# Three moves in the head of an attention stage: when the stacks are cleared, in which order two transfers are queued, and where the second-half maxima of the first group are computed

## What was changed

Three things in the head, none in LOOP or END:

1. GpSimd's two memsets of the stacks `sk` and `sq` wait for the semaphore that VectorE raises after normalising the rows, and no longer for the one that says that the reciprocal deviations are ready.
2. In HEAD the first `top` of group 4 stands ahead of the `stack` of group 5; it stood behind it.
3. The 32 LATE products of group 4 and its second `top` no longer stand ahead of group 4's sets. They are spread over sets 0 to 2, and that `top` stands behind set 2. Of group 5, the EARLY products go to sets 3 to 5 (sets 0 to 2 before), the first `top` behind set 6 (set 3 before), and the LATE ones to sets 6 to 10 (sets 3 to 10 before).

```diff
+    def of_group(ahead, shares):
+        return [[(ahead,) + m for m in share] for share in shares]
+
+    SHARES = of_group(1, spread_over(EARLY, SIZES[:3]) + spread_over(LATE, SIZES[3:]))
+    FIRST_SHARES = (of_group(0, spread_over(LATE, SIZES[:3]))
+                    + of_group(1, spread_over(EARLY, SIZES[3:6]) + spread_over(LATE, SIZES[6:])))
+    TOPS = {3: (1, 0), N - 1: (1, 1)}
+    FIRST_TOPS = {2: (0, 1), 6: (1, 0), N - 1: (1, 1)}
...
     def group(g, first=False, ahead=True, nxt=True, tail=False):
+        shares, tops_at = (FIRST_SHARES, FIRST_TOPS) if first else (SHARES, TOPS)
         for i in range(N):
-            share = SHARES[i] if ahead and i < len(SHARES) else []
+            share = [("max", g + m[0]) + m[1:] for m in shares[i]] if ahead and i < len(shares) else []
             cut = len(share) // 2
             yield "scores", g, i, 0
-            for m in share[:cut]:
-                yield ("max", g + 1) + m
+            yield from share[:cut]
             yield "scores", g, i, 1
             yield from weighed(g, i - LAG, first)
...
-            for m in share[cut:]:
-                yield ("max", g + 1) + m
+            yield from share[cut:]
...
             if nxt and i in (0, 1):
                 yield "qk", g + 2, i
             if nxt and i == 1:
                 yield "spill", g + 2
                 yield "stack", g + 2
-            if ahead and i == 3:
-                yield "top", g + 1, 0
-            if ahead and i == N - 1:
-                yield "top", g + 1, 1
+            if ahead and i in tops_at:
+                yield "top", g + tops_at[i][0], tops_at[i][1]
...
     HEAD = Segment([("load",), ("weights",), ("stats",), ("split",), ("norm",)] + X + [("ready",), ("qk", 4, 0), ("qk", 4, 1), ("spill", 4)]
-                   + [("stack", 4)] + VALUES + [("qk", 5, 0), ("qk", 5, 1), ("spill", 5), ("stack", 5)]
-                   + [("max", 4) + m for m in EARLY] + [("top", 4, 0)] + [("max", 4) + m for m in LATE] + [("top", 4, 1)]
+                   + [("stack", 4)] + VALUES + [("qk", 5, 0), ("qk", 5, 1), ("spill", 5)]
+                   + [("max", 4) + m for m in EARLY] + [("top", 4, 0), ("stack", 5)]
                    + list(once(group(4, first=True), {})))
...
                     elif kind == "split":
-                        pool.wait_ge(m1.rstd_ready, 1)
+                        pool.wait_ge(an_ready, 1)
                         pool.memset(sk[:].bitcast(F32), 1.0).then_inc(filled, 1)
                         pool.memset(sq[:].bitcast(F32), 0.0).then_inc(filled, 1)
```

More of the change, by code:

```diff
@@ L1036, in spread_over @@
         return [products[ends[n]:ends[n + 1]] for n in range(len(sizes))]
-    SHARES = spread_over(EARLY, SIZES[:3]) + spread_over(LATE, SIZES[3:])
-    assert len(SHARES) == N - 1
+    def of_group(ahead, shares):
[5 more added lines that the diff above has]
+    FIRST_TOPS = {2: (0, 1), 6: (1, 0), N - 1: (1, 1)}
+    assert len(SHARES) == len(FIRST_SHARES) == N - 1
     TURNS = [(ch, half) for ch in range(KC) for half in range(2)]
```

## What the kernel has to compute

```python
def attn(x, W1, b1, Wp, bp):            # x: (4, 1024, 256), 16 heads of 16
    h = x @ W1 + b1                     # W1: (256, 768)
    h = swapaxes(h.reshape(B, S, 16, 48), 1, 2)
    q, k, v = h[..., :16], h[..., 16:32], h[..., 32:]
    w = einsum('bhqd,bhkd->bhqk', q, k) / 4
    mask = tril(ones((S, S)))
    w = softmax(w * mask - (1 - mask) * 1e6, axis=-1)
    a = einsum('bhqk,bhkd->bhqd', w, v)
    return swapaxes(a, 1, 2).reshape(B, S, E) @ Wp + bp

x = x + 0.5 * ffn(layernorm(x))
x = x + attn(layernorm(x))
x = x + 0.5 * ffn(layernorm(x))
```

## Where the time went without the edit

| what | value |
|---|---|
| time, median of 3 runs (lowest to highest) | 1831.97 us (1829.35 to 1834.77) |
| the profiled execution: its own time, its span | 1833.78 us, 1832.0 us |
| busy: PE, DVE, ACT, POOL | 83%, 68%, 35%, 28% |
| last scatter of the first expert layer on POOL | 522.80 us |
| first transposes of the normalised rows on PE | 558.20 us |
| last qk matmul of group 5, then first maximum of group 4 on PE | 576.37 us, 596.02 us |
| first stack reads of group 4, of group 5 issued | 584.04 us, 605.32 us |
| negated first-half maxima of group 4, negated second-half ones (DVE) | 604.69 us, 624.34 us |
| first scores of group 4 (set 0) on PE | 624.23 us |
| PE busy and granted clock, 596 to 606 us | 8.08 of 10 us, 0.50 |
| PE busy and granted clock, 606 to 624 us | 15.32 of 18 us, 0.50 |
| PE busy and granted clock, 624 to 637 us | 12.59 of 13 us, 0.55 |
| PE busy and granted clock, 641 to 663.5 us | 19.02 of 22.5 us, 1.00 |
| DVE busy, 606 to 624; 624 to 637; 641 to 663.5 us | 17.26; 6.38; 17.96 us |

### Profiler output for the unedited kernel

How to read it: one execution, slowest core, us unless ns; L and a number is a source line. 1 busy time by engine, 2 the same in 40 slices (tenths; PEclk the granted TensorE clock), 3 DMA queues, 4 the chain that set the end, 5 groups by cost and what they waited for, 6 DMA issues and landing times. The chain is left out here.

```text
span 1832.0 us, 31576 instructions
## 1 busy us (share of the span) xinstructions
PE 1523.9 (83%) x10976; PEld 1106.2 (60%) x10976; DVE 1250.5 (68%) x3664; ACT 636.0 (35%) x1092; POOL 507.1 (28%) x457
## 2 busy tenths in 40 slices
PE   4239999999933889898998889988843799999997
PEld 2238999999933434453445444543332699999997
DVE  6667667777533778778777877776358677676763
ACT  2113333333201155544454445434610333333321
POOL 2023445444341012111211121112100344444443
PEclk9559999999976588998799879986965899999999
DMA  5423443343232243342334233423020243443322
GB/s 184 144 73 82 87 88 74 84 93 69 33 72 60 60 101 77 78 86 86 80 72 81 92 81 68 81 65 69 2 96 22 89 94 89 87 88 75 82 47 29
DMA packets 84990, 142.87 MB, mean 78 GB/s; under 512 B 10816, under 2 KB 69056, under 8 KB 81728
## 3 DMA queue, kind: packets, MB, share of 16 engines
q1 hardware_dynamic: 60096, 106.72, 22.0%
q0 software_dynamic: 24768, 34.62, 11.3%
HBM read 94.64 MB, written 50.59 MB: 79 GB/s over the span
## 5 line engine op out<-in xcount | busy, mean ns | idle before, releaser
L1466 ACT ACTIVATE expo_a<-bankB_a 128x1024 f32<-128x1024 f32 (+3 forms) x384 | 299.2, 811 | 305.9 <-PE bankB_a L1400 303.4
L842 ACT ACTIVATE act_f<-up 128x512 f32<-128x512 f32 x256 | 153.4, 599 | 474.7 <-PE up L777 464.4
L1383 PE MATMUL bankA_a<-sk_a,sq_a 63*128 63x512 f32 (+3 forms) x768 | 252.3, 464 | 62.3 <-DVE first_top_a L1531 20.3
L795 PE MATMUL down<-w_hi,h_hi 128*128 128x256 f32 x1024 | 289.0, 282 | 2.8 <-DVE h_lo L906 2.8
L795 PE MATMUL down<-w_hi,h_lo 128*128 128x256 f32 x1024 | 289.8, 283 | 0.0
L795 PE MATMUL down<-w_lo,h_hi 128*128 128x256 f32 x1024 | 289.6, 283 | 0.0
L1383 PEld LDWEIGHTS bankA_a<-sk_a,sq_a 63*128 63x128 f32 x768 | 120.4, 209 | 248.2 <-DVE first_top_a L1531 103.7
L899 DVE CAST h_hi<-act_f 128x512 fp32r<-128x512 f32 x256 | 112.0, 438 | 221.4 <-ACT act_f L842 211.7
L1308 POOL TENSOR_SCALAR_AFFINE_SELECT expo_a<-expo_a 128x512 f32<-128x512 f32 x128 | 81.4, 638 | 547.0 <-ACT expo_a L1466 547.0
L777 PE MATMUL up<-xs_hi,w_hi 128*128 128x512 f32 x512 | 209.0, 408 | 4.6 <-DVE xs_lo L867 4.6
L795 PEld LDWEIGHTS down<-w_hi,h_hi 128*128 128x128 f32 x1024 | 195.4, 191 | 14.3 <-DVE h_lo L906 4.1
(11 more groups left out here) (172 smaller groups left out, 2325.1 us busy)
## 6 DMA issues: line engine op xcount, KB each, us to landing
w_in<-in_L_ffn_w_dram SPq DMA_DIRECT2D x32, 1024.0 KB, 6.4
sq_a<-q_rows SPq DMA_DIRECT2D x32, 256.0 KB, 5.3
sk_a<-k_rows SPq DMA_DIRECT2D x32, 256.0 KB, 6.9
table<-row_n SPq DMA_DIRECT2D x4, 1056.0 KB, 8.2
table<-row_a SPq DMA_DIRECT2D x4, 1056.0 KB, 4.9
xin<-in_L_attn_x_dram SPq DMA_DIRECT2D x4, 1024.0 KB, 9.6
xin_a<-x SPq DMA_DIRECT2D x4, 1024.0 KB, 6.6
q_rows<-qk_hi_a SPq DMA_DIRECT2D x16, 256.0 KB
```

Of the source, the lines that this page charges most:

```text
L795: last = pe.matmul(down[:, q % 2, 0:C], h[:, b, j, q * P:(q + 1) * P], w[:, eb, j, :], start=(n == 0), stop=(n == len(terms) - 1))
L842: up_ring.emptied(act.activation(act_f[:, j % 2, :], up[:, j % 2, :], ACT.Gelu))
L1383: pe.matmul(bankA[:, k, 0:k1 - k0], sq[rows, g % NS, h % 2, qt * P:(qt + 1) * P], sk[rows, g % NS, h % 2, k0:k1], start=True, stop=True).t ...
L1466: ringB.emptied(act.activation(ex[:, i % NX, p:G:2, 0:HALF - cols(i)], bankB[:, p, :, 0:HALF - cols(i)], ACT.Exp, scale=SCALE))
```

## Forecast, written ahead of the run

One chain (normalise, qk, spill, stack, maxima, top, scores) sets the time. Group 5 starts near 643.3 + 22.5 + 5.5 - 1.2 = 670 us, 6.5 us later; with 2 us for the clock, 1840 us, range 1828 to 1851.

## Measured

Slower: a run takes 0.97% more time than it did.

The kernel after took 1846.93 us (median of 4 runs, 1841.95 to 1854.9), the kernel before beside it 1830.66 us (4 runs, 1820.51 to 1834.77). The ratio is 1.0097, with a 95% interval from 1.0062 to 1.0131: slower by 1%, inside the forecast range. The profiled execution of after took 1841.95 us, the fastest of its four, against 1833.78 us before.

What follows compares the result with a forecast made beforehand.

Steps and rivals of the forecast that it cites:

- a transfer of maxima would be held up: Group 4's second top queues in SyncE's order behind spill 6 and stack 6, landing 26.3 us after the spill.
- The clearing: Head, first normalisation: with later memsets, everything to the first-half maxima of group 4 comes 10.3 us earlier.
- The place of set 4: Group 4: qk 6 ends at 617 us, the top lands 26.3 us later, so set 4 waits until 643.3 us.
- run dry at 628: Ahead of set 4: TensorE runs out of work near 628 us and idles some 15 us.
- The way from set 4 to the next group: Set 4 to group 5: 22.5 us plus 5.5 of EARLY products less a 1.2 us wait; group 5 near 670 us.
- 2 us for the clock: After the idle stretch: half clock may cost another 0 to 8 us, of which 2 are counted.
- The forecast's reason for a low clock: Ahead of set 4: some 15 us of idling may put TensorE back to half clock, 0 to 8 us.
- The strongest way to a gain: Sets 0 to 3: overlap ends qk 6 near 612, head saves 7 us, 1825 us; chance of faster 0.14.
- The forecast of 8 us: Whole kernel: slower, at 1840 us, with group 5 starting 6.5 us later and 2 us counted for the clock.

Runs made afterwards that it cites:

- one with the wait partly filled: The kernel after with 40 more score products, read by nothing, in TensorE's wait ahead of set 4 of group 4: 1851.22 us, ratio 1.0116.
- the spread kernel: The kernel after with the second top of group 4 moved ahead of spill 6 and stack 6: 1829.96 us, ratio 0.9989.
- the unspread one: The kernel before with the later clearing and group 4's first top ahead of stack 5, LATE products still ahead of the sets: 1825.61 us, ratio 0.9961.

## Review

### Why the prediction was right, and where its sum was off

The forecast was 1840 us and slower, for the reason that a transfer of maxima would be held up. It came out at 1846.93 us, ratio 1.0097 (1.0062 to 1.0131), for that reason.

**The main cause.** The kernel after is slower because one short transfer is held up. In the first group of the head, the transfer of the second-half maxima is now made while SyncE, which takes its steps in order, still has the next-but-one group's queries and keys (group 6's) to write out and to read back. Those maxima were ready at 622.92 us, their transfer was issued at 634.97 and TensorE, which needs it for set 4, stood 17.25 us until 643.13. With the transfer moved ahead of that write and read alone, the wait fell to 1.68 us, group 5 started 12.5 us earlier, and the kernel took 1829.96 us, ratio to before 0.9989 (0.9967 to 1.001).

**The clearing.** The forecast said that with GpSimd's memsets behind the first normalisation all that follows comes 10.3 us earlier, by the normalisation's 12.99 against 2.67 us. The trace of before shows how: one of its eight instructions took 10742 ns where the median is 409, until both of GpSimd's memsets were over. The other seven ran behind the memsets, and VectorE's own memset, beside the first of them, took the same 1.98 us as in the kernel after without one. The Trainium skill, page "SBUF — State Buffer", section "SBUF: two separate sides", says that GpSimd and a VectorE operation in a two-port mode take a shared pair of ports in turn, each for a whole instruction. The trace agrees that VectorE was blocked rather than slowed; it adds that VectorE didn't get in between the two memsets, at 548.8 us. In which mode the operation ran is in no trace. With the later clearing alone the kernel took 1817.73 us, ratio to before 0.9919 (0.9889 to 0.9948), and group 5 started 12.4 us earlier. The forecast was 2 us short, and the clock accounts for that: the first products of the queries and keys came 0.43 us apart before (1.2 GHz) and 0.23 us after (2.4 GHz). In the one other kernel with the later clearing where they came 0.43 us apart again, the first scores started 2.9 us later behind the normalisation than in the kernel after.

**The place of set 4.** The forecast had the queries and keys of group 6 ready to be written out at 617 us, and 26.3 us from there to set 4, as a top behind such a write and read had taken before: 643.3 us. (By its own two rows that stretch is 663.47 - 637.01 = 26.5 us.) The write was issued at 615.91 us and set 4 came 27.2 us behind it, at 643.13 us; so the closeness of the sum is in part luck, 1.1 us too late and 0.9 us too short. TensorE was expected to run dry at 628 and did after 625.9. Two other kernels with this order, one with the clearing put back and one with the wait partly filled, needed 27.7 and 27.5 us. That the wait is on SyncE's order could be read from the list of steps alone, its length from one earlier case in the trace.

**The way from set 4 to the next group: the term that was mis-sized.** The forecast had the 22.5 us of before, plus 5.5 us of added maxima, less a wait of 1.2 us, which is 26.8 us, and counted 2 us for the clock, in a range of 0 to 8. Measured: 31.85 us, so by this sum the clock's part is some 5 us. That it is the clock rests on kernels with the same instructions there: the way took 31.85 and 31.87 us at a mean clock of 0.80, 34.94 and 34.95 at 0.69, 36.48 at 0.60. Two estimates for a full clock, both drawn through the first two of these levels: by the mean clock (3.1 us for 0.11) 31.85 - 0.20 x 28 = 26.2 us; by the time at half clock (3.1 us more way for some 9 us more of it, and 12.7 us of it in the kernel after) 27.4 us. The sum without a clock, 26.8 us, lies between them. No run had that way at a full clock, so the split, 4.4 to 5.6 us for the clock, stays an estimate.

The forecast's reason for a low clock, that the idle stretch puts TensorE back to half speed, is not borne out: the clock was down to 0.50 at 622 us, 4 us before TensorE began to stand, and with the stretch gone the mean clock on that way was lower still, 0.69 instead of 0.80. Twice as many score products in sets 0 to 3 made it 0.60. What sets the clock there is open.

**What became of the spreading.** The strongest way to a gain was that VectorE and TensorE overlap in sets 0 to 3. They didn't to any use. With the held-up transfer mended, set 4 starts 83.07 us behind the normalisation; with the second-half products kept ahead of the sets, 83.12 us. The 15 us that were saved at set 0 are gone by set 4. VectorE does its steps in order too: with the products between the sets its second top came 31.71 us behind the first, ahead of them 19.65 us, and the difference is nearly all in 5.37 us of waiting until set 0 had started and in 6.96 us of waits and work for group 6's queries and keys, which now lie between the products. That accounts for the time in the trace; no run moved these steps to test it. And 11 first-half products of the next group come behind set 4 that stood ahead of it before. From there the spread kernel took 34.95 us and the unspread one 23.10. VectorE's busy time from the first top to group 5 is the same (46.22 and 46.17 us); TensorE's is 5.9 us more (56.87 and 51.02), at the lower clock.

**The sum, as the traces have it at the start of group 5:** clearing -12.4 us, spreading +11.8 (118.02 less 106.22 us from the normalisation on), held-up transfer +12.5, the order of first top and stack 5 +0.3; together +12.2 us, which is the 130.48 less 118.32 us of the two kernels. These are steps along one chain of kernels, so they add up by construction, and in another order a step can be worth something else: the clearing was worth 13.1 us in the kernel after. Later stages move the sum by some microseconds: at the last top of the kernel the profiled execution of after is 6.7 us behind before's, at the end 8.2 us. The median over runs is 16 us higher; after's profiled execution was its fastest, and what its slower ones lost more is in no trace. The forecast of 8 us is what the trace shows; the median is near twice that, still inside the stated range.

### What to carry to other kernels

Where one engine issues all transfers in order, a short transfer that compute awaits has to be placed in that engine's list by what it would stand behind, not by when its data are ready: a 2 KB row per head waited here for 2.5 MB of others. Before work is moved to overlap with other work, look at which steps it will stand behind on its own engine: VectorE's products took 19.65 us from top to top ahead of the sets and 31.71 us between them, waits included, and nothing was gained up to set 4. And when a small change is three changes, time each alone: here the later clearing alone gained 0.8% (0.4% in the kernel that also had the transfers reordered), and the three together cost 1%.

### What the runs showed of the hardware that was not expected

- The 40 filling products of 512 columns on 64 rows took 5.41 us together, 0.135 us each, where products of 512 columns on all 128 rows start 0.23 us apart at full clock. They were given to the upper and lower 64 rows in turn, so it seems that two of them ran side by side; no run timed such products on one half of the rows alone.
- The clock came up during those 5.41 us of dense products, 1.00 in 632 to 636 us, and was back at 0.50 in 640 to 644 us while TensorE stood. Yet in the stretch behind set 4 it stayed at 0.50 for 13 us with TensorE busy without a gap (4.00 of 4.00 us in each window shown), and in the kernel with the filled wait for 18 us with 0.2 us of gaps. How busy TensorE is by the trace does not by itself say when the clock comes up.
- VectorE was held not for one memset of GpSimd but for two in a row, 10742 ns in a single instruction.
